# Expert products moved into the second graph's edge loop, and a pair loop for the first graph

## The diff under test

The first graph's tiles now come in pairs of one block, so that a group is two pairs, and the number of groups goes from 415 to 439. With leaky_relu(s) = 0.6 s + 0.4 |s|, the linear part of a score is computed per node and per edge attribute, ScalarE takes |s|, and one of two halves gets its source rows added by VectorE. A group's high and low score parts are turned into one 32-row operand, so a head's row of a tile takes one product where it took two; sums of a pair are accumulated in one bank, and each pair is scaled and added to the totals in one operation each.

In the second graph's loop each of the first 196 groups also computes one unit, which is one expert on one pair of blocks, without its gate, and stores 256x256 results in memory. The last 85 groups have no unit. After the gates, a tail loads x1 and the four experts' results of each pair, and VectorE adds them with their gates. Of the diff, added lines of the parts that decide are shown; removed lines are those of the loops above.

```diff
+        self.run, self.row = run, width + extra
+        tiles = (edges + BLOCKS * (run * P - 1)) // (run * P) * run
...
+G1 = Graph("gnn", 200000, 32, DIMS, HEADS + HEADS * (DIMS + 1), 2 + EDGE_DIM + 1, EDGE_DIM + 1, 2)
+G2 = Graph("ffn", 131072, 32, EXPERTS, HEADS * (EXPERTS + 1) + HEADS, 2, 0, 1)
...
+            def sums(t, p):
...
+                wait(pe, s.size[p] if p in ROWS_ON_PE else s.added[p], t.g)
+                if p == 0:
+                    wait(pe, s.ohT, (t.g + 1) * 3)
+                    wait(pe, s.trow[t.half], t.half_uses * 32 + 32)
+                if p in ROWS_ON_PE:
+                    wait(pe, s.tab[o], t.uses * 64 + 64)
+                for j in (2 * p, 2 * p + 1):
+                    dst = SUM[p][:, (j % 2) * FEAT:(j % 2 + 1) * FEAT]
...
+            def masked(t, j):
+                for h in range(HEADS):
+                    c = j * HEADS + h
+                    last = nc.tensor.matmul(MASKED[j % 2][:, h * P:(h + 1) * P],
+                                            select[:, c:c + 1].broadcast_to([2 * GROUP * HEADS, P]), scoreT[:, t.half, :], start=False, stop=(h == HEADS - 1))
+                last.then_inc(s.m_psum, 1)
...
+            def aggregate(t, p):
                 o = t.slot
+                wait(pe, s.agg_read, t.g * PAIR + (p - 1))
+                for j in (2 * p, 2 * p + 1):
+                    pe.wait_ge(s.pay, t.g * GROUP + (j + 1))
+                    last = nc.tensor.matmul(AGG[p][:, 0:g.acc], oh[:, o, j, :],
+                                            tab[:, o, j * g.row + HEADS:(j + 1) * g.row],
+                                            start=(j % 2 == 0), stop=(j % 2 == 1))
+                last.then_inc(s.agg_psum, 1)
...
+            def size(t, q):
+                c = slice(q * 512, (q + 1) * 512)
+                if q in ROWS_ON_PE:
+                    wait(act, s.split, t.g)
+                    wait(act, s.s_psum[q], t.g + 1)
+                else:
+                    wait(act, s.added[q], t.g + 1)
+                nc.scalar.activation(sums_sb[:, c], SUM[q][:, :] if q in ROWS_ON_PE else sums_sb[:, c],
+                                     ACT.Abs).then_inc(s.size[q], 1)
...
             def body(t, left):
+                start = isinstance(t.g, int) and t.g == 0
+                if not start:
+                    exponent(t.near(-1))
+                    weigh_rows(t.near(-1), (0, 1))
+                if left >= 1:
+                    size(t.near(1), 0)
+                if left >= 2:
                     copies(t.near(2))
+                if not start:
+                    weigh_rows(t.near(-1), (2, 3))
+                if left >= 1:
+                    size(t.near(1), 1)
                 rescales(t)
             copies(step_of(0))
+            size(step_of(0), 0)
+            size(step_of(0), 1)
...
             def total(t):
                 sc = score[:, t.slot, :]
+                wait(v, s.linear, t.g + 1)
+                wait(v, s.tab[t.slot], t.uses * 64 + 64)
+                n.wait()
+                n.add(nc.vector.tensor_tensor(tile_base[:, :].rearrange("p (j h) -> p j h", h=HEADS),
+                                              LINEAR.rearrange("p (j h) -> p j h", h=HEADS),
+                                              tab_rows(t.slot)[:, :, 0:HEADS], ALU.add))
+                n.link(nc.vector.tensor_reduce(sc, sums_sb[:, :].rearrange("p (c d) -> p c d", d=DIMS), AX.X, ALU.add))
+                n.link(nc.vector.tensor_tensor(sc, sc, tile_base[:, :], ALU.add))
+                n.link(nc.vector.tensor_copy(score_split[:, t.half, 0:GROUP * HEADS], sc))
+                nc.vector.tensor_tensor(score_split[:, t.half, GROUP * HEADS:], sc, score_split[:, t.half, 0:GROUP * HEADS],
                                         ALU.subtract).then_inc(s.split, 1)
...
+            def scale_old(t, regs, p):
                 wait(v, s.rescale, t.g + 1)
...
+            def add_new(t, regs, p):
+                wait(v, s.agg_psum, t.g * PAIR + (p + 1))
+                a = rows_of(regs, p)
+                nc.vector.tensor_tensor(a, a, AGG[p][:, 0:g.acc], ALU.add).then_inc(s.agg_read, 1)
...
                 else:
                     r8 = register_blocks(mybir.EngineType.DVE, g, (t.g - 1) * GROUP, 2 * GROUP)
                     before_regs, regs = list(r8)[:GROUP], list(r8)[GROUP:]
+                u, b = t.near(1), t.near(-1)
+                if not start:
+                    shift(b)
                 if left >= 1:
+                    add_rows(u, 0)
+                tile_max(t, range(GROUP))
+                if left >= 1:
+                    add_rows(u, 1)
+                wait(v, s.m_read, t.g * GROUP + GROUP)
+                tm = tmax[:, :, :].rearrange("p (q j) h -> p q j h", j=2)
+                n.add(nc.vector.tensor_tensor(pair_max[:, :, :], tm[:, :, 0, :], tm[:, :, 1, :], ALU.max))
+                if not start:
+                    scale_old(b, before_regs, 0)
+                wait(v, s.me_psum, t.g - (SLOTS - 1))
+                wait(v, s.rescale, t.g - (SLOTS - 1))
+                n.wait()
+                maximum(t, regs, 0)
+                if left >= 1:
+                    weigh(u, 0)
+                n.wait()
+                maximum(t, regs, 1)
+                if not start:
+                    add_new(b, before_regs, 0)
+                n.wait()
+                falls(t)
+                if not start:
+                    scale_old(b, before_regs, 1)
+                if left >= 1:
+                    weigh(u, 1)
+                    total(u)
+                if not start:
+                    n.wait()
+                    add_new(b, before_regs, 1)
                 if left >= 3:
                     onehots(t.near(3))
+                if left >= 1:
+                    turn(u)
             for g0 in range(3):
...
+        def unit_hidden(pe, u, q, w, into):
+            z = zT[:, bass.ds(q * 2, 2), :]
+            for half in range(2):
+                wait(pe, hid_ready, u * 2 + (half - 1))
+                for c in (2 * half, 2 * half + 1):
+                    for r in range(2):
+                        last = nc.tensor.matmul(
+                            into[half][:, (c % 2) * 2 * P:(c % 2 + 1) * 2 * P].rearrange("p (t n) -> p t n", t=2),
+                            w[:, r, c * P:(c + 1) * P], z[:, :, r * P:(r + 1) * P], start=(r == 0), stop=(r == 1))
+                last.then_inc(hid_psum, 1)
+        def unit_output(pe, u, w, into):
+            wait(pe, hid_ready, u * 2 + 2)
+            wait(pe, y_read, u)
+            for h in range(2):
+                for c in range(4):
+                    last = nc.tensor.matmul(into[:, h * FEAT:(h + 1) * FEAT], hid[:, c, h * P:(h + 1) * P],
+                                            w[:, c, :], start=(c == 0), stop=(c == 3))
+            last.then_inc(y_psum, 1)
+        def unit_gelu(act, u, e, banks2):
+            wait(act, y_psum, u)
+            for half in range(2):
+                wait(act, hid_psum, u * 2 + (half + 1))
+                for c in (2 * half, 2 * half + 1):
+                    last = nc.scalar.activation(hid[:, c, :], banks2[half][:, (c % 2) * 2 * P:(c % 2 + 1) * 2 * P],
+                                                ACT.Gelu, bias=b1_sb[:, e, c:c + 1])
+                last.then_inc(hid_ready, 1)
...
+            with engine.Fori(1, full) as k:
+                for o in range(UNROLL):
+                    body(Step(k, o), AHEAD, True)
+            for g in range(UNROLL * full, UNROLL * (full + 1)):
+                body(step_of(g), groups - 1 - g, True)
+            runs = (groups - AHEAD - UNROLL) // UNROLL
+            with engine.Fori(full + 1, 1 + runs) as k:
+                for o in range(UNROLL):
+                    body(Step(k, o), AHEAD, False)
+            for g in range(UNROLL * (1 + runs), groups):
+                body(step_of(g), groups - 1 - g, False)
...
+            def body(t, left, some):
+                start = isinstance(t.g, int) and t.g == 0
+                unit = unit_at(t, 0, some)
+                penalty(t, 0)
+                penalty(t, 1)
+                wait(pe, s.scoreT, t.g + 1)
+                masked(t, 0)
+                masked(t, 1)
+                if unit:
+                    unit_hidden(pe, unit[0], unit[1], w1_sb[:, unit[2], :, :], HID)
+                if not start:
+                    edge_max(t.near(-1))
+                for j in (2, 3):
+                    penalty(t, j)
+                    masked(t, j)
+                if left >= 2:
+                    transposes(t.near(2))
+                if unit:
+                    unit_output(pe, unit[0], w2_sb[LOOP_EXPERTS[unit[2]]], Y)
+                if not start:
+                    aggregate(t.near(-1))
+                if left >= 2:
+                    sums(t.near(2))
+                if left >= 1:
+                    score_transpose(t.near(1))
+            for g0 in (0, 1):
+                transposes(step_of(g0))
...
```

(189 more changed lines are left out.)

814 lines of the change are left out of this document (454 added, 360 removed).

## The computation

```python
# layer 1: heads = 4, 64 numbers each
x_l, x_r = ln(x) @ W_l.T + b_l, ln(x) @ W_r.T + b_r
s     = leaky_relu(x_l[src] + x_r[dst] + e_attr @ W_e.T, 0.2)     # edges and self loops
alpha = softmax over the edges of one dst of (s * att).sum(-1)
h     = segment_sum(alpha * x_l[src], dst) + bias
x1    = x + ln(x) + silu(h)
# layer 2: gates, then experts
z      = ln(x1)
g      = z @ W_gat                                                # heads = 4, 4 numbers each
agg    = the same kind of attention over the second edge list, on g
gate   = softmax of the two largest of mean over heads of ln(agg), else 0
out    = x1 + z + sum_e gate[:, e] * (gelu(z @ W1[e] + b1[e]) @ W2[e] + b2[e])
```

## Where the time went without the edit

| quantity | value |
|---|---|
| time, median of 3 | 13627.66 us (13627.63 to 13641.02) |
| profiled execution, its time and its span | 13638.96 us, 13637.0 us |
| busy share PE, PEld, DVE, ACT, POOL | 74%, 61%, 70%, 28%, 42% |
| mean granted TensorE clock | 0.849 |

### One profiled run, no edit

How to read it: one execution, slowest core, us unless ns; L and a number is a source line. 1 busy time by engine, 2 the same in 40 slices (tenths; PEclk the granted TensorE clock), 3 DMA queues, 4 the chain that set the end, 5 groups by cost and what they waited for, 6 DMA issues and landing times. The chain is left out here.

```text
span 13637.0 us, 247593 instructions
## 1 busy us (share of the span) xinstructions
PE 10071.2 (74%) x63175; PEld 8364.0 (61%) x63175; DVE 9595.1 (70%) x33927; ACT 3810.9 (28%) x12095; POOL 5704.9 (42%) x5781
## 2 busy tenths in 40 slices
PE   0000266089999999999999985359999999979999
PEld 0000022078888888888888874247777777768887
DVE  7788777088888888888888887866666666631111
ACT  0000011044555455554545542111111111112222
POOL 0477777746666666663333320013333333310000
PEclk9999866599999999999999996556666666679999
DMA  1011133123333333333333332230000000100000
GB/s 64 7 12 12 32 79 77 19 79 82 84 85 85 85 81 85 84 84 83 84 82 83 84 78 66 73 35 7 7 6 6 7 7 6 7 24 17 17 17 15
DMA packets 1057632, 662.93 MB, mean 49 GB/s; under 512 B 627178, under 2 KB 997859, under 8 KB 1056416
## 3 DMA queue, kind: packets, MB, share of 16 engines
q1 hardware_dynamic: 787182, 328.27, 9.6%
q0 software_dynamic: 203136, 264.19, 9.4%
q10 hardware_dynamic: 66610, 64.40, 1.5%
HBM read 556.92 MB, written 99.34 MB: 48 GB/s over the span
## 5 line engine op out<-in xcount | busy, mean ns | idle before, releaser
L801 POOL DMA_INDIRECT wide<-xl_table,rec x1660 | 1673.4, 1008 | 2496.1 <-PE bank L884 1963.1
L1053 DVE TENSOR_REDUCE tmax<-bank 128x4 f32<-128x512 f32 x2784 | 1888.7, 690 | 792.2 <-PE bank L860 661.0
L860 PE MATMUL bank<-ident_b,score_lo 128*128 128x128 bf16 x11136 | 1931.0, 252 | 0.0
L860 PE MATMUL bank<-ident_b,score_hi 128*128 128x128 bf16 x11136 | 1925.1, 252 | 0.0
L801 POOL DMA_INDIRECT wide<-gate_table,rec x1124 | 1145.9, 1019 | 1843.5 <-PE bank L880 1480.5
L533 POOL DMA_INDIRECT records<-staged_rec,staged_slot x1563 | 1681.9, 1076 | 504.8 <-issue 463.7
L839 PE MATMUL bank<-wide 128*128 128x256 f32 (+1 forms) x5568 | 1459.0, 353 | 374.2 <-DMA wide<-xl_table,rec 301.9
L951 ACT ACTIVATE wide<-wide,weight 128x65 f32<-128x65 f32 x6640 | 1685.1, 341 | 13.4
L880 PE MATMUL bank<-wide 128*128 128x260 f32 (+1 forms) x5568 | 1527.5, 369 | 136.4 <-DVE wide L1048 73.2
L1069 DVE SCALAR_TENSOR_TENSOR arena<-arena,rescale,bank 128x65 f32 x6640 | 1427.8, 275 | 252.1 <-issue 213.2
L860 PEld LDWEIGHTS bank<-ident_b,score_lo 128*128 128x128 bf16 x11136 | 1290.9, 116 | 469.8 <-issue 247.6
(11 more groups left out here) (224 smaller groups left out, 18298.6 us busy)
## 6 DMA issues: line engine op xcount, KB each, us to landing
wide<-xr_table SPq DMA_DIRECT2D x1660, 128.0 KB
records<-staged_rec,staged_slot POOLq DMA_INDIRECT x2587
wide<-xl_table,rec POOLq DMA_INDIRECT x1660
wide<-adst_table SPq DMA_DIRECT2D x1124, 2.0 KB
wide<-gate_table,rec POOLq DMA_INDIRECT x1124
records<-wide SPq DMA_DIRECT2D x4, 3942.5 KB, 24.5
rec<-records SPq DMA_DIRECT2D x415, 38.0 KB
xl_table<-wide ACTq DMA_DIRECT2D x49, 260.0 KB, 2.7
```

What stands on the lines that cost most here:

```text
L801: nc.gpsimd.indirect_dma_start(out=tab[:, o, j * g.width:(j + 1) * g.width], out_offset=None, in_=gathered[g], in_offset=bass.IndirectOffs ...
L860: last = nc.tensor.matmul(bank[:, h * P:(h + 1) * P], half[:, t.half, c:c + 1].broadcast_to([P, P]), ident_b[:, :], start=False, stop=(h = ...
L1053: nc.vector.tensor_reduce(tmax[:, j, :], MASKED[j % 2][:, :].rearrange("p (h e) -> p h e", h=HEADS), AX.X, ALU.max).then_inc(s.m_read, 1)
```

## A guess before measuring

The prediction took a chain through ScalarE to bound the first loop. From 13628 us, -430 (first loop), +650 (second loop), -1110 (experts replaced by tail) and +40 (nodes, finish) gave about 12790; it predicted 12800 us, range 12350 to 13300.

## Timing with the edit

New time over old: 1.0055, so slower.

The changed kernel takes 13705.21 us (median of 5; 13691.45 to 13728.36) against 13631.06 us for the kernel before: a ratio of 1.0055 with a 95% interval of 1.0042 to 1.0068. It is slower by half a per cent, where some 830 us less were forecast.

A forecast was written before the change was run, and what follows sets the result against it.

The forecast's parts named there:

- A unit (one expert on one pair of blocks) adds 7.1 us: Second loop, 196 groups: a unit costs a quarter of the experts' 31.2 us a pair, less bias; such groups take 14.4 us.
- Halved score products leave some 7 us: Second loop: halved score products cut a 10.46 us group to some 7 us; the 85 groups without a unit take about 9.
- ScalarE's chain: First loop: shifted scores release ScalarE's work, VectorE's 4.5 us must follow before the next shift; 11.5 us a group, 5050 us.
- The tail needs about 400 us: After the gates: loading 64 MB at 161 GB/s takes about 400 us, above VectorE's 230; with start and end 420, 1110 less.
- Added work in nodes and finish costs 40 us: Node stages and finish: work added there lengthens the kernel by 40 us.
- The way to slower that was named: First loop held at 5480 us, unit groups 17 us through engine waits, others 10.5, tail 600: some 14000 us; slower 0.05.

## Review

### Why the prediction was wrong

The main cause of the measured outcome is TensorE's clock. The change takes the score products over 32 rows instead of 128, and with them the clock falls to 0.50 in 193 of 194 groups with a unit and in 97 groups of the first loop that have no long wait. The halved products save nothing that would make up for it. With these products taken over 128 rows again (the added rows zero, nothing else changed) the clock fell in 84 groups with a unit and in none of the 97, and the kernel took 12873.69 us, 5.4% under the kernel before, where the changed kernel takes 13705.21 us, 0.55% over it.

- **A unit (one expert on one pair of blocks) adds 7.1 us, so groups with one take 14.4 us.** They took 17.0, which is 196 x 2.6 us, or some 510 us, of the miss. The unit was priced at the expert stage's clock of 0.99. In the loop the clock fell to 0.50 once a group, behind products of 20 and 4 columns and a wait of 1.18 us for the turned scores, and the hidden products ran at 1.2 GHz: 6.50 us instead of 3.6. With useless products put into that wait, the clock stayed up, the hidden products took 3.72 us, a group 14.3 us and the kernel 13178.22 us. The step that failed is the clock: a price at one mix of work was carried into another. The price of the work itself was not too low: over 128 rows, the 110 groups in which the clock did not fall took 13.3 us.

- **Halved score products leave some 7 us, and groups without a unit take about 9.** They took 10.9 us, at a clock of 0.50 throughout, with TensorE busy for 902 of 923 us. Before, with twice the products, a group of this loop took 10.5 us at a mean clock of 0.64. What the products saved, the lower clock and the changes of row count took back (85 x 1.9 us, some 160 us of the miss). The forecast does not say what lies between its 7 us and its 9. Over 128 rows these groups took 10.3 us at 0.54.

- **ScalarE's chain makes a first-loop group 11.5 us, times 439.** The loop took 12.7 us a group, and over 439 groups that is 530 us of the miss. The price of a group was right for two groups in three: the 286 at the full clock took 11.6 us. They took 11.6 us as well with the score products over 128 rows, which made TensorE's work shorter, and with useless products, which made it longer, so in the changed kernel TensorE's work was not their bound. That it is ScalarE's chain was not tested. What failed is the multiplication by 439, which put two terms at nothing. At the end of each pass of the loop body (every eighth group) VectorE stands still for some 3.4 us behind its branch, the clock falls, and the group takes 18.4 us: 53 x 6.8 us, or 360 us. The kernel before has a pause of VectorE once in eight groups too, for which TensorE waits up to 3.0 us, ten times in 1000 us; its 13.2 us a group held them, and the new price did not. And in 97 other groups the clock falls and costs 1.5 us each, some 140 us; these falls were gone with products over 128 rows and with useless products added. The rest is 11.6 against 11.5. The pairs also raise the count of groups from 415 to 439, 5.8%, so that 12.7 us a group is a longer loop than 13.2 was.

- **The tail needs about 400 us, since a large load moved 161 GB/s.** Gates and tail together take 337 us where gates and experts took 1617: 1280 us less, against 1110 forecast. One load's time to landing is no ceiling for loads that overlap: in the last 227 us the kernel moved 275 GB/s. This term was mis-sized by 170 us, to the good.

- **Added work in nodes and finish costs 40 us.** It cost nothing: the first loop begins 5 us earlier than before and the finish takes 41 us less.

- **The way to slower that was named** had groups with a unit at 17 us, the others at 10.5, the first loop not shortened and a tail of 600 us. The first three came about true, the tail did not. Its reason for the 17 us, waits between engines, was not what cost: the 1.2 us wait stays with products over 128 rows (1.45 us in one group, 1.07 in the next), and such a group takes 14.1 us. That 17 us stood there is luck. It was given 5%.

The miss by terms: first loop 530 us, groups with a unit 510, groups without 160, less 170 for the tail and 80 for the 40 us that weren't needed and the 41 us saved. That makes 950 us. The terms of the forecast add up to 12778 us (12790 was written), and the profiled execution took 13728.36, 950 more.

Left open: why a product over 32 rows and one over 128 follow each other late, and whether the clock answers to the rows, or to something that goes with them. The runs show that either more rows or other work brings the clock back. No run took away the pause behind VectorE's branch, which keeps the first loop at 12.2 us a group with products over 128 rows.

### What to carry to other kernels

Price TensorE's products at the clock and the row count that the new loop will have, not at those of the stage they come from: read the granted clock in windows of 1 us over one iteration, and see which products fall into the slow part. Read a whole pass of an unrolled loop, not one group: a price that holds for most groups leaves out what happens once a pass. Packing operands into fewer rows to halve a count of small products is not a saving until the times from start to start have been measured, at the changes of row count above all; zero rows were free here. If the clock falls at a wait that can't be removed, wide products moved into it (or even useless ones) can shorten the loop.

### What the runs showed of the hardware that was not expected

- Products of 128 columns (bf16) over 32 rows followed each other at 56 ns at the full clock, as those over 128 rows did. The Trainium skill's page "TensorE: Matmul & The Clock Gate" (🎯 Why this matters for your kernels, the row on small-K matmuls) says "K=32 single mm = same time as K=128", and the spacing within such a run agrees with it.
- A change of row count between two products cost about 0.1 us each way. A penalty product of 512 columns over 128 rows took 0.32 us from its start to the start of a product over 32 rows, and 0.21 to 0.22 us to one over 128 rows; back from 32 rows to 128 it was 0.15 us instead of 0.06. The weights of the first product over 32 rows were loaded when it was due, 0.32 us after the penalty product's start, and those of one over 128 rows from that start on.
- In the first loop, VectorE recorded nothing for some 3.4 us behind its branch back to the loop's head, in 52 of 53 passes, while the queue called "instruction" moved data.
- 1.8 us of added, useless TensorE work in a group made the group 2.7 us shorter.
- A mean clock could not be read off the busy share: in the groups with a unit TensorE was 93% busy at 0.80 with products over 32 rows, and 92% busy at 0.93 over 128.
- ScalarE loads a function table twice in each group with a unit, since GELU and the exponential take turns; 59 groups between 10500 and 11500 us of the kernel after hold these rows. TensorE's only wait between these times is for the turned scores, and with useless products in that wait it waited no more, with these loads still in each group; so they did not hold it up there.

```profile
L1741 ACT ACT_TABLE_LOAD x59 | 75.7, 1283 | 1.0
L1545 ACT ACT_TABLE_LOAD x59 | 75.7, 1283 | 39.1 <-ACT wide L1553 39.1
```
